# A transformer layer on eight cores: VectorE's feed-forward subtractions ahead of the norm of x1, GpSimd's additions after the second of them

**Profile.** How to read it: one execution, slowest core, us unless ns; L and a number is a source line. 1 busy time by engine, 2 the same in 40 slices (tenths; PEclk the granted TensorE clock), 3 DMA queues, 4 the chain that set the end, 5 groups by cost and what they waited for, 6 DMA issues and landing times.

```text
span 385.7 us, 7895 instructions; the slowest of 8 cores (382.8 to 385.7 us)
## 1 busy us (share of the span) xinstructions
PE 364.1 (94%) x3147; PEld 355.9 (92%) x3147; DVE 252.0 (65%) x435; ACT 210.6 (55%) x576; POOL 125.9 (33%) x140
## 2 busy tenths in 40 slices
PE   6889989989999999999999999998999899999991
PEld 6889888979999999999999999998999889999991
DVE  2467997695379914995269914898259854754825
ACT  4546876981539444674529534674347822743720
POOL 1033154760625025230624015280021722612502
PEclk9989999999999999999999999999999999999997
DMA  7896238307303570127403480034601180110201
GB/s 183 247 260 193 43 82 281 103 14 215 74 3 103 143 192 2 50 68 236 88 2 95 97 246 3 20 92 134 153 2 42 61 237 5 43 41 2 82 2 41
DMA packets 27093, 38.34 MB, mean 99 GB/s; under 512 B 2864, under 2 KB 23472, under 8 KB 27056
## 3 DMA queue, kind: packets, MB, share of 16 engines
q1 hardware_dynamic: 27056, 37.83, 35.8%
HBM read 25.24 MB, written 9.44 MB: 90 GB/s over the span
## 4 chain that ended last, share of the span: by engine, by line
PE 66%; DVE 14%; ACT 7%; DMA 5%; issue 3%; POOL 2%; SPq 2%; POOLq 0%; DVEq 0%; ACTq 0%
PE ps_rows L739 24%; PE ps_work L541 20%; PE ps_rows L541 9%; PE ps_att L541 6%; PE ps_att L626 3%; DMA xT_early<-in_xT 3%; DMA w_s_raw<-in_w 3%; ACT probs L854 3%; DVE probs L1066 2%; PE ps_work L594 1%; DVE qk_flat L1093 1%; PE ps_att L576 1%; DVE probs L1053 1%; DVE x L1128 1%; PE ps_work L598 1%
## 5 line engine op out<-in xcount | busy, mean ns | idle before, releaser
L1133 DVE TENSOR_TENSOR h_lo<-h_raw,h_hi 128x512 fp32r<-128x512 f32 x48 | 36.0, 762 | 56.3 <-ACT h_hi L912 56.3
L739 PE MATMUL ps_rows<-w_s_hi,h_lo 128*128 128x384 f32 x192 | 65.6, 342 | 6.0 <-DVE h_lo L1133 3.4
L907 ACT ACTIVATE h_raw<-ps_work,cols_s 128x256 f32<-128x256 f32 x76 | 31.9, 471 | 60.3 <-PE ps_work L541 55.3
L739 PE MATMUL ps_rows<-w_s_hi,h_hi 128*128 128x384 f32 x192 | 64.6, 337 | 0.0
L739 PE MATMUL ps_rows<-w_s_lo,h_hi 128*128 128x384 f32 x192 | 64.5, 336 | 0.0
L541 PE MATMUL ps_work<-x1T_hi,w_s_lo 128*128 128x256 f32 x228 | 64.5, 283 | 0.0
L541 PE MATMUL ps_work<-x1T_lo,w_s_hi 128*128 128x256 f32 x228 | 64.4, 283 | 0.0
L541 PE MATMUL ps_work<-x1T_hi,w_s_hi 128*128 128x256 f32 x228 | 63.9, 280 | 0.0
L854 ACT ACTIVATE probs<-probs,neg_max 128x128 f32<-128x128 f32 x128 | 49.6, 391 | 17.9 <-DVE neg_max L1058 17.9
L460 POOL TENSOR_SCALAR mean_sq<-sum_sq 128x1 f32<-128x1 f32 x32 | 9.9, 308 | 115.3 <-ACT squares L882 66.7
L541 PEld LDWEIGHTS ps_work<-x1T_hi,w_s_hi 128*128 128x128 f32 x228 | 43.3, 190 | 0.0
(11 more groups left out here) (176 smaller groups left out, 937.4 us busy)
## 6 DMA issues: line engine op xcount, KB each, us to landing
probs_blocks<-probs SPq DMA_DIRECT2D x12, 512.0 KB, 3.9
probs<-probs_blocks SPq DMA_DIRECT2D x48, 128.0 KB, 4.0
w_s_raw<-in_w SPq DMA_DIRECT2D x6, 768.0 KB, 11.2
x_in<-in_x SPq DMA_DIRECT2D x8, 384.0 KB, 3.2
x_last<-in_x SPq DMA_DIRECT2D x8, 384.0 KB, 3.1
xT_raw<-in_xT SPq DMA_DIRECT2D x7, 384.0 KB, 3.8
qk_last<-qk_flat SPq DMA_DIRECT2D x42, 64.0 KB, 2.4
out<-y SPq DMA_DIRECT2D x7, 384.0 KB, 2.8
```

The lines of the kernel that those rows point to most:

```text
L739: mm = pe.matmul(ps_rows[b][:, 0:d], h[sta][:, m % H_RING, at:at + P], w2_s[mov][:, 2 * m + j], start=(m == 0 and j == 0 and i == 0), stop ...
L907: e = act.activation(h_raw[:, m % H_RING, j * toks:(j + 1) * toks], up_bank(g, m)[:, j * toks:(j + 1) * toks], ACT.Silu, bias=b1_col[:, 2 ...
L1133: dve.tensor_tensor(h[LO][:, m % H_RING], h_raw[:, m % H_RING], h[HI][:, m % H_RING].bitcast(F32), ALU.subtract).then_inc(h_lo[m], 1)
```

**Timings so far.**

| what | value |
|---|---|
| median of 3 runs | 389.42 us (389.28 to 392.22) |
| the profiled execution, its own time | 387.47 us |
| its span on the slowest core (core 2) | 385.7 us |
| PE busy | 364.1 us, 94% of the span |
| DVE busy | 252.0 us, 65% |
| ACT busy | 210.6 us, 55% |
| POOL busy | 125.9 us, 33% |
| PE waiting for h_lo (list of waits) | 3.4 us in 2 places, longest 2.1 us |
| PE waiting, "issue", before the line of `down` | 2.6 us, once |

**Computes.**

```python
q, k, v = split_heads(x @ wq + bq), split_heads(x @ wk + bk), split_heads(x @ wv + bv)
scores = jnp.einsum('bhqd,bhkd->bhqk', q, k) * scaling + attn_bias[:, None, :, :]
ctx = jnp.einsum('bhij,bhjd->bhid', softmax(scores), v)
x1 = rmsnorm(x + ctx @ wo + bo, alpha1, gamma1)
ff = jax.nn.silu(x1 @ w1 + b1) @ w2 + b2
x2 = rmsnorm(x1 + ff, alpha2, gamma2)
out = layernorm(x + x2)
```

**Modification.** On VectorE, from slot 3 on, the norm of x1 of the first graph moves from behind the block transpose to behind `normalise(g_scores, 1, 1)`, which follows the first feed-forward subtraction. The norm of x1 of the second graph and the layer norm of the second graph move behind the second subtraction and the second block transpose. On GpSimd, the addition of b2 to x1, and with it all that stands behind it in its list, waits for the second subtraction.

```diff
@@ gpsimd, slot_program
                 if live(g_ff):
 
+                    pool.wait_ge(h_lo[1], through(g_ff))
                     pool.wait_ge(x1T_done, through(g_ff))
                     pool.tensor_tensor(x1[:, g_ff % 2], x1[:, g_ff % 2], row(B2),
                                        ALU.add).then_inc(x1_b2_ready, 1)
@@ vector, slot_program
                 if live(g_scores) and not blocks_by_pe(g_scores):
                     transpose_blocks(g_scores, 0)
-                if live(g_attn):
-                    norm1(g_attn, 0)
                 if t == 2:
-                    norm1(g_attn, 1)
+                    for b in range(PAIR):
+                        norm1(g_attn, b)
                 if live(g_scores) and t > 1:
                     normalise(g_scores, 1, 0)
...
                 if live(g_scores) and t > 2:
                     normalise(g_scores, 1, 1)
                 if live(g_attn) and t > 2:
-                    norm1(g_attn, 1)
-                if live(g_out) and g_out < last:
-                    layer_norm(g_out, 1)
+                    norm1(g_attn, 0)
                 if live(g_ff):
                     for m in range(1, steps):
                         hidden_lo(g_ff, m)
-                        if m == 1 and live(g_scores) and not blocks_by_pe(g_scores):
-                            transpose_blocks(g_scores, 1)
+                        if m == 1:
+                            if live(g_scores) and not blocks_by_pe(g_scores):
+                                transpose_blocks(g_scores, 1)
+                            if live(g_attn):
+                                norm1(g_attn, 1)
+                            if live(g_out) and g_out < last:
+                                layer_norm(g_out, 1)
```

**After the run.** The edit saved 1.2% of the run time.

The changed kernel takes 384.32 us (median of 4 runs, 383.49 to 384.63) against 390.04 us before (median of 4, 389.28 to 392.22): a ratio of 0.9877, with a 95% interval of 0.9836 to 0.9917, so 3 to 6 us faster (the quotient of the two medians alone is 0.9853, or 5.7 us). The profiled execution took 383.49 us, with a span of 381.7 us on its slowest core, 4.0 us under the span before.

What follows compares the result with a forecast made beforehand. TensorE, busy 94% of the span, was taken to bound the kernel, so only its waits for h_lo could give time: -2.60 - 1.28 + 0.7 = -3.2 us, from 389.4 to 386.2 us, range 383.2 to 388.4.

Steps and rivals of the forecast that it cites:

- The wait in slot 3: First feed-forward slot: TensorE idles 2.60 us for the late subtraction h_lo; the change should remove this, -2.60 us.
- The wait of 1.28 us in slot 7: Last slot that still projects: TensorE idles 1.28 us while VectorE operations wait for GpSimd's additions; should go, -1.28 us.
- The return of the wait in slot 8: Slot after the last that projects: the 2.12 us TensorE wait moves one product on and grows by some 0.7 us.
- the last addition end when it ended before: Slot 8: GpSimd's last addition ends at 310.96 as before, the layer norm at about 311.5, the third subtraction about 312.2.
- the last two slots would give nothing: Last two slots: no gain, as TensorE waits for no h_lo there.
- The way to a slower kernel: Three middle slots: moved collisions make TensorE wait about 2 us in each, giving 392 us; slower by over 1%: chance 0.06.
- The collision itself: VectorE beside GpSimd: each GpSimd addition costs one VectorE operation about 2 us; three additions hold up about three operations.

**Why the prediction was right, and where its terms were off.**

**The main cause.** (A slot is measured here from one of VectorE's subtractions for the transposed x1 to the next; there is one in each slot.) The kernel is faster, 390.04 to 384.32 us, because the first feed-forward subtraction of slot 3 no longer stands behind two VectorE operations that GpSimd holds up (2.34 and 2.10 us instead of about 0.6 each). TensorE had waited for it 1.8 to 2.9 us, and in five of eight cores ran at 1.2 instead of 2.4 GHz for 3.4 us afterwards. The slot took 43.1 to 45.7 us before, by core, and takes 41.0 us after. With that slot alone put back to the old order and the old waits, the kernel took as long as before: a ratio of 1.0002 (0.9967 to 1.0036) where the whole change has 0.9877.

**The range and the direction held.** 386.2 us was forecast, within 383.2 to 388.4, and 384.32 was measured. The forecast sum was -3.2 us; the spans of the profiled executions differ by 4.0 us and the medians by 5.7, and the interval of the ratio reaches from 3 to 6 us. A gain of over 1% had been given a chance of 0.36 only, and one within 1% a chance of 0.58. In part the sum came near by luck, as its misses partly cancel: half clock in slot 3, which it left out, gave 1.0 us more in the mean over the cores; half clock in slot 8 and the waits in slot 9, also left out, cost 1.4; and slot 8 without half clock became 0.4 us shorter, where 0.7 more had been forecast.

**The wait in slot 3, put at 2.60 us, was mis-sized.** It is worth 3.5 us in the mean over the cores, and up to 4.7 us in the core where the slot was longest; the time is that of the slowest core. The wait was priced as idle time alone. On core 2, the core that the page before shows, the clock did not fall in this slot, and the slot fell by 2.8 us, close to the wait of 2.60. Windows over the granted clock show a stretch at half clock behind the wait in five other cores, which costs about 1.5 us each time: less its wait, slot 3 took 41.2 to 41.3 us without the stretch and 42.8 to 42.9 with it. The Trainium skill, on its page "TensorE: Matmul & The Clock Gate" (section "HAM oscillation — how this bites in real kernels"), describes a kernel in which waits for DMA, longer than the waits here, throttle TensorE, so that the next work starts cold. The rows here agree in part: behind waits of 1.8 to 2.9 us the granted clock was 0.50 in five cores and stayed at 1.00 in three.

**The wait of 1.28 us in slot 7 was right.** It went, and the slot fell from 45.3 to 43.8 us. But the prediction put this down to two things together, the order on VectorE and the hold that keeps GpSimd's additions back until the second subtraction. With the order alone, and the additions as early as before, slot 7 also took 43.8 us, and the whole kernel had the ratio 0.9876 (0.9839 to 0.9914). With the hold alone slot 7 took 43.8 us as well: either is enough.

**The return of the wait in slot 8 was foreseen, its size not.** The prediction said that three additions would now hold up the second norm and the layer norm and that the wait would move one down product on and grow by 0.7 us. It moved one product on, but was 1.88 us instead of 2.12. The sum had the last addition end when it ended before, 30.1 us into the slot; it ended 29.5 us in (core 2), so the layer norm and the third subtraction came earlier than forecast too. The loss came in another way. In four cores the clock now fell to half behind this wait (slot 8 took 37.9 us, against 36.3 in the four without), and in others TensorE then waited up to 1.9 us in slot 9 for the softmax blocks. Together slots 8 and 9 lost 1.0 us.

**That the last two slots would give nothing was a step that failed.** Slot 9 took up to 33.5 instead of 31.4 us. The late layer norm delays the store of y, and the stores of the softmax blocks stand behind it in SyncE's list. On one core (core 4) the blocks were ready at 298.2 us and their stores issued at 304.0, 30.3 us into slot 8 instead of 26.8. The prediction followed the moved operations to TensorE by way of h_lo only, not by way of the DMA queue.

**The way to a slower kernel did not occur.** Collisions behind the second subtraction could have made TensorE wait in the middle slots; those took 43.80 us before and after on every core.

**The collision itself was read rightly:** a VectorE operation that is held up ends just after the GpSimd operation beside it, 0.2 to 0.6 us in the cases read here. In slot 8 of the changed kernel the addition from 300.86 to 303.01 us ends 0.4 us before the 0.56 us norm operation that became 2.08 us long. The Trainium skill, page "SBUF — State Buffer" (section "SBUF: two separate sides"), calls the port pair that both engines share "an **exclusive lock**, not a bandwidth split", taken by VectorE operations with two inputs from SBUF (against a GpSimd operation that reads SBUF) or in a two-port mode. By that rule the operations that read PSUM and the block transpose pass undisturbed, and the traces agree: in slot 8 of the kernel before, the transpose that began at 309.17 us, inside the addition from 308.67 to 310.96, took 1.23 us, and with GpSimd idle one took 1.21; with the order alone, two operations that read PSUM took 0.86 us together inside an addition, as long as without one.

**The better half.** With GpSimd's additions held back until the second subtraction, and VectorE's order left as it was, the kernel took 381.0 us, a ratio of 0.9797 (0.9746 to 0.9849). It keeps a small wait in slot 3 (0.25 to 1.1 us, no fall of the clock) and removes those of slots 7, 8 and 9, as the layer norm then runs alone (0.48 us) ahead of the second subtraction (0.69 us).

**What to carry to other kernels.**

Price a wait of the bounding engine by the granted clock behind it and on all cores, not by its idle time on the one core that the page shows: here a wait of 2.9 us on one core went with 4.7 us of its time. When two engines hold each other up, do not ask how many collisions there are but what stands behind them; moving them behind the urgent operation takes its wait away as well as avoiding them does, until the next urgent operation is reached. And follow a delayed operation into the DMA queue too, where a store that waits for it holds up all stores behind it.

**What the runs showed of the hardware.**

In the kernel before, waits of 1.8 to 2.9 us ahead of the same product in slot 3 were followed by half clock in five cores and not in three (2.1 and 2.6 us without, 1.8 and 1.9 us with). With slot 3 put back in the changed kernel, one of 3.0 us had none behind it. So the length of the wait alone does not decide it. In slot 8 a wait of 2.1 us was followed by half clock in one of eight cores of the kernel before, and one of 1.9 us in four of eight of the changed kernel; one of 1.7 us, with the order alone, in none. Where it came, it lasted 3.4 us and cost 1.5 us. GpSimd is held up by VectorE too: with the hold alone, its power operation for the inverse roots took 1.09 us where it began together with VectorE's softmax product (69.18 and 69.17 us, core 1), and the next one, with VectorE idle, 0.55 us.
